# A decoder layer on one core: the keys' rope product and its swapped half as two matmuls in the row halves of the array

**Profile.** How to read it: one execution, slowest core, us unless ns; L and a number is a source line. 1 busy time by engine, 2 the same in 40 slices (tenths; PEclk the granted TensorE clock), 3 DMA queues, 4 the chain that set the end, 5 groups by cost and what they waited for, 6 DMA issues and landing times.

```text
span 1150.4 us, 28703 instructions
## 1 busy us (share of the span) xinstructions
PE 1101.5 (96%) x11420; PEld 763.6 (66%) x11420; DVE 818.0 (71%) x1429; ACT 707.8 (62%) x1243; POOL 472.0 (41%) x688
## 2 busy tenths in 40 slices
PE   8989799999999999999998899899999999999998
PEld 3444455555555555655554566679998999989987
DVE  5989769879779779779776756665666665655562
ACT  5777577687786777778676666554444444444433
POOL 1649484683882873964856512310000000110000
PEclk9999899999999999999998899999999999999999
DMA  4223345656565665666646332432222211112100
GB/s 131 56 63 88 86 73 86 132 106 101 126 94 110 124 115 96 133 138 143 141 88 219 103 121 66 134 95 51 51 53 67 51 48 47 47 48 50 29 19 10
DMA packets 164213, 101.82 MB, mean 89 GB/s; under 512 B 94289, under 2 KB 144593, under 8 KB 163185
## 3 DMA queue, kind: packets, MB, share of 16 engines
q1 hardware_dynamic: 162928, 99.78, 39.2%
q10 hardware_dynamic: 1152, 0.21, 0.1%
HBM read 62.72 MB, written 14.67 MB: 67 GB/s over the span
## 4 chain that ended last, share of the span: by engine, by line
PE 60%; DVE 12%; POOL 10%; issue 8%; ACT 4%; SPq 3%; DMA 3%; ACTq 0%; POOLq 0%; DVEq 0%
PE proj L581 13%; PE out L1792 5%; DVE conv L1213 5%; PE turned_v_chain L1792 5%; PE proj L1854 4%; PE turned_v_chain L1866 4%; PE proj L1731 4%; POOL inverse L1490 3%; POOL rank_one L1487 3%; PE gram L596 3%; PE gram L1766 2%; PE proj L1780 1%; PE turned_v_chain L587 1%; PE proj L1841 1%; PE out L605 1%
## 5 line engine op out<-in xcount | busy, mean ns | idle before, releaser
L1213 DVE SCALAR_TENSOR_TENSOR conv<-proj,kq_weights,conv 128x504 f32<-128x504 f32 (+2 forms) x261 | 189.7, 729 | 66.3 <-ACT conv L920 60.6
L581 PE MATMUL proj<-xT,vg_weights 128*128 128x512 f32 x384 | 194.1, 629 | 3.5 <-DMA vg_weights<-in_vg_w 2.2
L2109 POOL TENSOR_TENSOR rope<-rope_part,rope_part 128x512 f32<-128x512 f32 x32 | 42.1, 1336 | 321.5 <-DVE rope_part L2040 321.5
L581 PE MATMUL proj<-xT,kq_weights 128*128 128x512 f32 x348 | 167.7, 607 | 1.3 <-DVE conv L1213 1.0
L1213 DVE SCALAR_TENSOR_TENSOR conv<-proj,vg_weights,conv 128x504 f32<-128x504 f32 (+2 forms) x192 | 139.6, 728 | 26.4 <-ACT conv L920 23.3
L1490 POOL TENSOR_TENSOR inverse<-inverse,rank_one 128x30 f32<-128x30 f32 (+14 forms) x240 | 134.5, 560 | 18.8
L1487 POOL TENSOR_TENSOR rank_one<-inverse 128x30 f32<-128x30 f32 (+14 forms) x240 | 118.1, 492 | 22.9 <-DVE inverse L1274 8.0
L581 PEld LDWEIGHTS proj<-xT,kq_weights 128*128 128x128 f32 x348 | 62.4, 190 | 76.5 <-issue 64.0
L581 PEld LDWEIGHTS proj<-xT,vg_weights 128*128 128x128 f32 x384 | 66.9, 193 | 57.9 <-issue 50.0
L596 PEld LDWEIGHTS gram<-keys_q 128*64 128x64 f32 x896 | 56.8, 136 | 42.5 <-issue 24.9
L920 ACT ACTIVATE conv<-proj,kq_weights 128x512 f32<-128x512 f32 x87 | 59.6, 685 | 40.7 <-PE proj L581 40.3
(11 more groups left out here) (274 smaller groups left out, 2390.3 us busy)
## 6 DMA issues: line engine op xcount, KB each, us to landing
kq_weights<-in_kq_w SPq DMA_DIRECT2D x32, 390.0 KB, 6.5
vg_weights<-in_vg_w SPq DMA_DIRECT2D x32, 390.0 KB, 6.8
o_scratch<-oT SPq DMA_DIRECT2D x32, 256.0 KB, 2.2
o_in<-o_scratch SPq DMA_DIRECT2D x16, 512.0 KB, 4.1
o_rs<-o_rs_quarters SPq DMA_DIRECT2D x88, 64.0 KB, 6.1
diagonal<-gram_decayed SPq DMA_DIRECT2D x128, 32.0 KB, 2.0
inverse<-inverse SPq DMA_DIRECT2D x32, 128.0 KB, 2.8
q_first<-rope SPq DMA_DIRECT2D x128, 32.0 KB, 1.9
```

The costliest lines, as they stand in the source:

```text
L581: mm = e.matmul(bank(c, u)[:], w[:, (k * 3 + c % 3) * 128:(k * 3 + c % 3 + 1) * 128], xT[g][:, k, :], start=(k == 0), stop=(k == KD - 1))
L1213: e.scalar_tensor_tensor(acc(c, u)[:, :, back:], src[:, :, 0:S - back], weights(c, u)[:, j:j + 1], acc(c, u)[:, :, back:], ALU.mult, ALU.a ...
L2109: e.tensor_tensor(turned[half][:].rearrange("p b r q -> p r b q"), parts[2 * half][:], parts[2 * half + 1][:], op).then_inc(s_turned, 1)
```

**Starting point.**

| what | before |
|---|---|
| time, median of 3 runs | 1148.92 us (1147.48 to 1149.34) |
| span of the profiled execution | 1150.4 us |
| PE (TensorE matmul) busy | 1101.5 us, 96% |
| DVE (VectorE) busy | 818.0 us, 71% |
| ACT (ScalarE) busy | 707.8 us, 62% |
| POOL (GpSimd) busy | 472.0 us, 41% |
| the chain that ended last | PE 60%, DVE 12%, POOL 10%, issue 8%, ACT 4% |

**Task.**

```python
kv_c = kv @ W_kvc                  # 2048 tokens x 256 -> 64
k_rope = _rope(kv_c @ W_kr, lk)    # 64 -> 64
def _rope(x, L):
    ...
    x1, x2 = (x[..., :half], x[..., half:])
    return jnp.concatenate([x1 * cos - x2 * sin, x1 * sin + x2 * cos], axis=-1)
```

**Change tried.** KR and KRS become one step, ROPE. The two weights lie below one another in one tile of 128 partitions: the product with W_kr reads the compressed keys in partitions 0 to 63 and writes bank OB, the swapped one reads their copy in partitions 64 to 127 and writes bank EB. Ahead of it TensorE waits until ScalarE has copied the high half of the chain out of EB. VectorE takes both banks out one after the other in that step. There are 18 steps in slots 10 to 27, and slots 28 to 31 have none; `prepared(i)` counts the copies out of PSUM up to step i, as ROPE has two of them.

```diff
-        w_kr = [t("w_kr", [KVC, 2 * R]), t("w_kr_swapped", [KVC, 2 * R])]
+        w_kr = t("w_kr_both", [2 * KVC, 2 * R])
...
-        KV, TOKENS, KR, KRS, QN, UVO = range(6)
+        KV, TOKENS, ROPE, QN, UVO = range(5)
...
-            if 0 <= i < 4 * NG:
-                return i, (KV, TOKENS, KR, KRS)[i % 4], i // 4
-            if 4 * NG <= i < 4 * NG + 2:
-                return i, QN, i - 4 * NG
-            if 4 * NG + 2 <= i < 4 * NG + 6:
-                return i, UVO, i - 4 * NG - 2
+            if 0 <= i < 3 * NG:
+                return i, (KV, TOKENS, ROPE)[i % 3], i // 3
+            if 3 * NG <= i < 3 * NG + 2:
+                return i, QN, i - 3 * NG
+            if 3 * NG + 2 <= i < 3 * NG + 6:
+                return i, UVO, i - 3 * NG - 2
             return None
+
+        prepared = lambda i: 4 * (i // 3) + (1, 2, 4)[i % 3] if i < 3 * NG else i + 1 + NG
...
                     elif kind == TOKENS:
-                        e.wait_ge(s_pout, i)
+                        e.wait_ge(s_pout, prepared(i - 1))
+                    elif kind == ROPE:
+                        e.wait_ge(s_whiout, s - LAG + 1)
                     wait(e, s_og, s - LAG - 1)
...
-                    elif kind in (KR, KRS):
-                        mm = e.matmul(OB[:], w_kr[kind - KR][:], kvs[0:64, :], start=True, stop=True)
+                    elif kind == ROPE:
+                        e.matmul(OB[:], w_kr[0:64, :], kvs[0:64, :], start=True, stop=True)
+                        mm = e.matmul(EB[:], w_kr[64:128, :], kvs[64:128, :], start=True, stop=True)
...
                         if prepare_at(s) is not None:
-                            e.wait_ge(s_pout, prepare_at(s)[0] + 1)
+                            e.wait_ge(s_pout, prepared(prepare_at(s)[0]))
                         output(ud)
...
-                    if kind in (KR, KRS):
+                    if kind == ROPE:
                         e.wait_ge(s_pmm, i + 1)
-                        if kind == KR:
-                            wait(e, d_rope, 32 * n)
-                        else:
-                            e.wait_ge(d_pout, 16 * (n + 1))
-                        e.tensor_tensor((t1, t2)[kind - KR][:].rearrange("p (b l) -> p b l", l=S),
-                                        OB[:].rearrange("p (b l) -> p b l", l=S),
-                                        table[kind - KR][:, None, :].broadcast_to([128, GB, S]), ALU.mult).then_inc(s_pout, 1)
+                        wait(e, d_rope, 32 * n)
+                        e.wait_ge(d_pout, 16 * (n + 1))
+                        for out, bk, by in ((t1, OB, table[0]), (t2, EB, table[1])):
+                            e.tensor_tensor(out[:].rearrange("p (b l) -> p b l", l=S), bk[:].rearrange("p (b l) -> p b l", l=S),
+                                            by[:, None, :].broadcast_to([128, GB, S]), ALU.mult).then_inc(s_pout, 1)
...
-                    if prepare_at(s) is not None and prepare_at(s)[1] == KRS:
+                    if prepare_at(s) is not None and prepare_at(s)[1] == ROPE:
                         i, _, n = prepare_at(s)
-                        e.wait_ge(s_pout, i + 1)
+                        e.wait_ge(s_pout, prepared(i))
                         e.tensor_tensor(t1[:], t1[:], t2[:], ALU.add).then_inc(s_padd, 1)
...
-    arrays["w_kr"], arrays["w_krs"] = np.concatenate([kr, kr], axis=1), np.concatenate([krs, krs], axis=1)
+    arrays["w_kr"] = np.concatenate([np.concatenate([w, w], axis=1) for w in (kr, krs)])
```

More of the change, by code:

```diff
@@ L351, in prepare_store @@
                     tok = slice(n * GT, (n + 1) * GT)
-                    if kind == KRS:
+                    if kind == ROPE:
                         e.wait_ge(s_padd, n + 1)
@@ L480, in sync @@
                     rotated = prepare_at(s - 1)
-                    if rotated is not None and rotated[1] == KRS:
+                    if rotated is not None and rotated[1] == ROPE:
                         prepare_store(*rotated)
@@ L524, in sync @@
                     if s == 2:
-                        for tile, n in ((w_kvc2, "w_kvc2"), (w_kr[0], "w_kr"), (w_kr[1], "w_krs"),
+                        for tile, n in ((w_kvc2, "w_kvc2"), (w_kr, "w_kr"),
                                         (table[0], "cos64"), (table[1], "sin64")):
@@ L528, in sync @@
                     now, then = prepare_at(s), prepare_at(s + 1)
-                    if now is not None and now[1] != KRS:
+                    if now is not None and now[1] != ROPE:
                         prepare_store(*now)
@@ L552, in prepare @@
                     if i == 0:
-                        e.wait_ge(d_pconst, 80)
+                        e.wait_ge(d_pconst, 64)
                     if kind == KV:
@@ L556, in prepare @@
                     elif kind in (QN, UVO):
-                        e.wait_ge(d_pin, 16 * (NG + 2 * (i - 4 * NG + 1)))
+                        e.wait_ge(d_pin, 16 * (NG + 2 * (i - 3 * NG + 1)))
                     elif kind == TOKENS:
-                        e.wait_ge(s_pout, i)
+                        e.wait_ge(s_pout, prepared(i - 1))
+                    elif kind == ROPE:
+                        e.wait_ge(s_whiout, s - LAG + 1)
                     wait(e, s_og, s - LAG - 1)
@@ L909, in prepare_copy @@
                         e.wait_ge(s_padd, NG)
-                        e.wait_ge(d_pout, 16 * (NG + i - 4 * NG))
+                        e.wait_ge(d_pout, 16 * (NG + i - 3 * NG))
                         some = slice(0, QC) if kind == QN else slice(0, 128)
```

**Forecast.** The prediction took TensorE to set the pace where the change acts: its key products fall from 8.4 to 4.6 us, saving 3.8 us, less 0.4 us, a gain of 3.4 us. It forecast 1145.5 us, from 1143.8 to 1148.3.

**Effect.** The kernel needs nearly the same time, 0.35% less.

The changed kernel takes 1145.26 us (median of 5 runs, 1141.91 to 1145.56) against 1148.31 us before (5 runs, 1147.48 to 1149.34). By the medians it is 3.05 us faster, a quotient of 0.9973. The ratio that goes by all ten runs is 0.9965, with a 95% interval of 0.9949 to 0.9982, so the gain is clear of the noise. Its size is known only to a few us.

A forecast was written before the change was run, and what follows sets the result against it.

The forecast's parts named there:

- The two large terms of the sum: In the joined steps' and emptied slots: TensorE's work falls by 3.8 us, less 0.4 us for slots VectorE fills.
- The inference from the chain: Chain matmuls in opposite quadrants start together, so key products in different row halves should too: 1.15 us per joined step.
- The slower rival: Joined steps: row halves don't overlap (2 x 1.05 us), second multiply delays key convolutions 2.7 us; 1151.6 us; slower: chance 0.05.
- the deduction for what is kept from the gain: 0.4 us taken off because VectorE may hold up two joined steps in full slots, and the emptied slots.
- all on the path to the end: After the last, emptied slots what follows simply starts earlier, so the whole 3.4 us gain shortens the kernel.

**Why the prediction was right in the time, and where its sum was off.**

The forecast was 1145.5 us, and 1145.26 us was measured. The cause of the gain is the one it named: the two products in different row halves run at the same time. That the two times lie within 0.24 us of each other is luck in part. The two large terms of the sum were off in opposite directions, and the clock has a share in the times: 25 executions of the kernel before spread from 1144.71 us (mean granted clock 0.993) to 1152.33 us (0.986), with 0.9904 on average, and the five of the changed kernel had 0.9922 on average. At a mean clock of 0.992 alone, two executions of the changed kernel took 1144.03 us on average and six of the kernel before 1146.45 us, a difference of 2.4 us.

- **The row halves run at once, and that is the cause of the gain.** The forecast took 1.15 us for the step with both products; it took 1.06 us, hardly more than the 1.05 us of one product, and both products start within 0.01 us of each other. So TensorE lost 8 x 1.05 - 4 x 1.06 = 4.16 us of work, not 3.8. With both products in the same row half and all else as changed, the step took 1.91 us and the kernel 1147.72 us, a ratio to the kernel before of 1.0006 (0.9993 to 1.0019), against 0.9965 (0.9949 to 0.9982) with the two halves. The Trainium skill says the same in "TensorEngine Tiling (Array Packing)", Key Properties: tiles operate independently and can run their weight loads and matmuls in parallel; the traces agree, with 1.91 us in one half against 1.06 us in two.

- **The inference from the chain held.** The forecast reasoned from matmuls in opposite quadrants, which started together, to products that use a row half and all columns. The runs bear it out. The slower rival, in which the halves don't overlap and a step takes 2 x 1.05 us, is refuted by the 1.06 us.

- **The weak step is the deduction for what is kept from the gain.** The forecast took off 0.4 us, for VectorE in the joined steps' slots and in the emptied ones. From the end of slot 10 to the end of slot 31, by a mark that ScalarE sets in each slot, the slots became only 2.25 us shorter in the profiled execution, so 4.16 - 2.25 = 1.91 us were kept. In the four emptied slots 3.64 us came back of 4 x 1.01 us (the last preparing step, UVO, from its start to the next projection), so 0.4 us were kept there. The slots 11 to 27 became 1.39 us longer, though TensorE had 8 x 1.05 - 4 x 1.06 - 4 x 1.01 = 0.12 us less to do in them. That part is not firm: a second execution, with the same program in these slots, took 345.34 us for them, 0.27 us less than before. The two differ mainly in TensorE's waits for loads by DMA, 1.7 us in the first and 0.4 us in the second. So the share that the loads keep changes from one execution to the next, and the sum put it at nothing, though the kernel before waited for loads too (1.0 us). What repeats in both executions is smaller: the token transposes of one group now stand in a slot in which VectorE also works for the solver, and that slot takes 20.05 us, against 19.56 to 19.61 us elsewhere. How far 0.4 us was too little on average stays open.

- **VectorE was named, GpSimd was not.** In one slot out of four, a loading slot, VectorE also transposes the solver's batches; there it is busy for 19.16 of 20.08 us even without a step, so such a slot doesn't shrink to 19.2 us; one more multiply of VectorE there lengthened it by 0.89 us. In the slot after it GpSimd's elimination and its scaling of W come last if GpSimd's sum of the two rope parts, 1.27 us, falls into the same stretch and TensorE has no step to do. With the empty slots put behind the loading slots and the joined steps into them, the empty slots took 20.40 to 20.43 us, TensorE waited 4.1 us for the scaled W, and the kernel took 1147.36 us, a ratio of 0.9994 (0.9977 to 1.0010), in spite of the same joined products. With the same steps, but the loading slots empty, it took 1144.19 us, a ratio of 0.9966 (0.9954 to 0.9978). The work taken from TensorE was the same 4.16 us, and the place of the steps decided whether it came back.

- **That the gain is "all on the path to the end" can't be checked to a few tenths.** The measured gain has an interval from 2.1 to 5.9 us by the ratio's interval; the slots' 2.25 us lie inside it. In the profiled executions 0.48 us more were gained up to the mark of slot 10, before any joined step; of these, 0.31 us are a shorter wait for the first load. What the remaining tenths come from stays open.

**What to carry to other kernels.**

Two products of 64 contraction rows with equally many columns cost TensorE the time of one here (1.06 us against 1.05 us), with their operands in different row halves and their results in different banks; both into one bank was not tried. The moving operand already had its copy in the upper partitions, so the change needed no copy. When work is taken from a busy engine in a pipeline of unequal slots, list for every kind of slot which engine comes second and by how much, and put the lighter step where the second engine has room. A step that is merely moved can give back the gain of one that was removed: with the same steps in other slots the kernel took 1144.19 or 1147.36 us. And compare two executions of the same stretch before reading a microsecond out of one trace: 17 slots of the same program took 347.00 us in one and 345.34 us in another.

**What the runs showed of the hardware that was not expected.**

- Each of the two float32 products has two records, and in different row halves they alternate: the first product at 180.78, the second at 180.79, both again at 181.32. In the same row half the records of the first product precede those of the second (180.86 and 181.82).
- A GpSimd operation that started together with an added VectorE multiply, both of whose operands lie in SBUF, took 1.11 us; the same operation took 0.56 us without the multiply. That is one occurrence in one trace; the slot grew by 0.56 us.
- The granted clock behind the last of these slots varies from one execution to the next: 0.74 and 0.91 over the same stretch, 600 to 620 us, of two traces (before and after the change), after a stretch (580 to 600 us) in which TensorE was busy for 17.53 and 17.56 us of 20. 0.74 and 0.91 are means between the levels of 1.2 and 2.4 GHz. From slot 31's mark to the end, six traces that have the same work there took 567.27 to 575.96 us.
